# Causal attention: a new order of its opening, and query transfers issued by ScalarE

**Profiler page.** The page is one execution under the profiler, slowest core; times in us unless marked ns, Lnnn a source line. Parts: engine busy times, 40 slices in busy tenths (PEclk is TensorE's granted clock), DMA queues, the critical chain, the costliest instruction groups (busy, mean ns, idle before and its releaser), DMA issues. The chain is left out here.

```text
span 2384.6 us, 35169 instructions
## 1 busy us (share of the span) xinstructions
PE 2071.9 (87%) x10756; PEld 1200.7 (50%) x10756; DVE 1569.8 (66%) x1963; ACT 1386.7 (58%) x2099; POOL 647.8 (27%) x790
## 2 busy tenths in 40 slices
PE   5489999978999994578999999999999985569998
PEld 2368888866888883323333323323223333545555
DVE  4667777766777775467778878776666534645555
ACT  4367777756777773234666666776777762223443
POOL 3222422432242242321232120000000002056675
PEclk9589999978999997579999999999999996589999
DMA  3000000000000000100000000000000001078895
GB/s 81 0 1 0 0 0 0 0 0 0 0 0 0 0 0 12 30 11 15 14 14 8 14 13 3 8 1 8 8 8 7 8 8 34 10 168 168 170 165 112
DMA packets 54476, 65.59 MB, mean 28 GB/s; under 512 B 20035, under 2 KB 30947, under 8 KB 54371
## 3 DMA queue, kind: packets, MB, share of 16 engines
q1 hardware_dynamic: 53651, 64.10, 12.8%
q10 hardware_dynamic: 720, 0.13, 0.0%
HBM read 52.10 MB, written 2.36 MB: 23 GB/s over the span
## 5 line engine op out<-in xcount | busy, mean ns | idle before, releaser
L1389 DVE TENSOR_REDUCE ca.peaks<-ca.pM 128x2 f32<-128x1024 f32 (+3 forms) x576 | 627.9, 1132 | 281.4 <-PE ca.pM L1137 154.0
L1293 ACT ACTIVATE ca.probs<-ca.pS 128x512 f32<-128x512 f32 (+3 forms) x1152 | 591.1, 559 | 289.0 <-PE ca.pS L1156 208.4
L1156 PE MATMUL ca.pS<-ca.QT,ca.KT 99*128 99x512 bf16 (+3 forms) x1152 | 422.8, 372 | 48.2 <-ACT ca.probs L1293 30.5
L1137 PE MATMUL ca.pM<-ca.KT,ca.QT 96*128 96x512 bf16 (+3 forms) x1152 | 383.0, 373 | 38.3 <-DVE ca.peaks L1389 24.1
L571 ACT ACTIVATE ga.attn<-ga.pS 128x1024 f32<-128x1024 f32 x256 | 263.6, 1030 | 155.9 <-PE ga.pS L496 139.2
L720 DVE TENSOR_TENSOR ga.attn_lo<-ga.attn,ga.attn_hi 128x1024 fp32r<-128x1024 f32 x256 | 313.9, 1226 | 35.5
L1156 PEld LDWEIGHTS ca.pS<-ca.QT,ca.KT 99*128 99x128 bf16 x1152 | 110.3, 97 | 360.2 <-ACT ca.probs L1293 308.0
L1173 PE MATMUL ca.pO<-ca.probs,ca.VA 128*32 128x512 f32 (+3 forms) x2304 | 290.1, 576 | 0.0
L573 ACT ACTIVATE ga.attn<-ga.attn 128x1024 f32<-128x1024 f32 x256 | 271.7, 1061 | 30.1
L716 DVE CAST ga.attn_hi<-ga.attn 128x1024 fp32r<-128x1024 f32 x256 | 179.0, 699 | 165.6 <-ACT ga.attn L573 165.5
L1342 POOL TENSOR_TENSOR ca.squares<-all.XC 128x256 f32<-128x256 f32 x16 | 9.8, 613 | 780.7 <-DVE all.XC L1427 780.7
(11 more groups left out here) (244 smaller groups left out, 2913.8 us busy)
## 6 DMA issues: line engine op xcount, KB each, us to landing
ex.wb<-wd SPq DMA_DIRECT2D x96, 160.0 KB
ex.wb<-wd SPq DMA_DIRECT2D x48, 256.0 KB
ex.wb<-wd SPq DMA_DIRECT2D x32, 224.0 KB
ex.wb<-wd SPq DMA_DIRECT2D x80, 64.0 KB
tok.x<-x SPq DMA_DIRECT2D x16, 256.0 KB, 8.2
ca.QT<-ca.QP SPq DMA_DIRECT2D x32, 96.0 KB, 2.3
ca.QT<-ca.QP SPq DMA_DIRECT2D x32, 64.0 KB, 2.1
out<-all.H SPq DMA_DIRECT2D x16, 128.0 KB, 5.7
```

The lines of the kernel that those rows point to most:

```text
L1137: last = pe.matmul(pM[:, h, 0:keys], QT[0:STACK, n % 3, h, t * P:(t + 1) * P], KT[0:STACK, b, h // 2, c * CH:c * CH + keys], start=True, s ...
L1156: last = pe.matmul(pS[:, h % 2, q0:CH], KT[:, b, h // 2, (c * CT + t) * P:(c * CT + t + 1) * P], QT[:, n % 3, h, q0:CH], start=True, stop= ...
L1293: act.activation(probs[:, e % 2, hh, q0:CH], pS[:, hh % 2, q0:CH], ACT.Exp, scale=float(HD) ** -0.5).then_inc(probs_made, 1)
L1389: dve.tensor_reduce(peaks[:, t, 2 * k:2 * k + 2, c:c + 1].rearrange("p h c -> p (h c)"), pM[:, 2 * k:2 * k + 2, 0:keys], AX.X, ALU.max).th ...
```

**Old kernel.**

| | us |
|---|---|
| median of 3 runs | 2391.63 |
| lowest to highest | 2390.78 to 2399.55 |
| profiled execution | 2386.42 |
| its span | 2384.6 |

**Reference program.**

```python
x = embed(x)
h = x + gated_attention(layernorm(x))
z = layernorm(h)                       # the input of the block
n = rmsnorm(z, ln1_w)
q = (n @ wq.T).reshape(B, T, 4, 16).transpose(0, 2, 1, 3)
k = (n @ wk.T).reshape(B, T, 2, 16).transpose(0, 2, 1, 3)
v = (n @ wv.T).reshape(B, T, 2, 16).transpose(0, 2, 1, 3)
q = q * cos + rotate_half(q) * sin
k = k * cos + rotate_half(k) * sin
k, v = repeat(k, 2, axis=1), repeat(v, 2, axis=1)
scores = where(causal, einsum("bhtd,bhsd->bhts", q, k) / 4, -1e30)
y = einsum("bhts,bhsd->bhtd", softmax(scores), v)
z = z + y.transpose(0, 2, 1, 3).reshape(B, T, 64) @ wo.T
out = h + z + experts(rmsnorm(z, ln2_w))
```

**Change tried.** Its parts:

- `normed_input` scales only the rows of the first twelve tiles (three chunks). The factor is kept, and VectorE scales the other 52 tiles after the first rope, in `prepare_rest`, which also splits the output weights and fills the rest of `VA`.
- VectorE splits the projection weights before it fills the first part of `VA`, and TensorE waits for the split at the first projection and no longer at its start.
- The plan's three opening entries are in a new order: what was in the second and third is partly done in the first, ahead of the raw scores.
- The first three projections go to `pO`, so that turned blocks in `pX` need not wait for them; rows 1 and 2 are copied by ScalarE, and the first query stack is made by GpSimd.
- Every query block's six transfers into `QT` are issued by ScalarE right behind its copy to `QP`, and no longer by SyncE, which keeps keys and shifts.

```diff
--- before.py
+++ after.py
@@ -150,7 +150,8 @@
                    {"wraw": [P, QKV],
...
                     "cos": [P, BT, HD],
-                    "sin": [P, BT, HD]},
+                    "sin": [P, BT, HD],
+                    "inv_std": [P, TILES]},
                    [(name, half, d[source]) for half in (0, C)
...
                    [("cos", None, d["cos"]), ("sin", None, d["sin"])])
@@ -758,7 +759,7 @@
         m = Scope(nc, ctx, "ln")
...
         root = m.sb("root", [P, TILES])
-        inv = m.sb("inv", [P, TILES])
+        inv = next_weights["inv_std"]
         ms = m.sb("ms", [P, TILES])
...
         root_made = m.sem("root_made")
@@ -787,7 +788,7 @@
             chain.then(dve.tensor_tensor(ms[:], ms[:], inv[:], ALU.mult))
...
             dve.tensor_scalar(shifted[:], ms[:], RMS_EPS, None, ALU.add).then_inc(shifted_made, 1)
-            chain.then(dve.tensor_tensor(XC[:], XC[:], bcast(inv[:], 2, C), ALU.mult))
+            chain.then(dve.tensor_tensor(XC[:, 0:SCALED, :], XC[:, 0:SCALED, :], bcast(inv[:, 0:SCALED], 2, C), ALU.mult))
             dve.wait_ge(root_made, 2)
...
             chain.ready()
@@ -882,12 +883,11 @@
     raw = [(n, u) for n in range(last) for u in range(len(units_of(n)))]
...
     ahead = before_block(1)
-    plan = [(None, [], [("split", 0), ("split", 1), ("rows", 0), ("project", 0), ("rope", 0), ("stack", 0), ("rows", 1),
-                        ("project", 1), ("split", 2), ("keys", 0), ("query", 0)]),
-            (None, raw[:ahead], [("rope", 1), ("keys", 1), ("stack", 1), ("rows", 2),
-                                 ("query", 1), ("project", 2)]),
-            (None, raw[ahead:raws_before(0)], [("rope", 2), ("shift", 0), ("keys", 2), ("stack", 2),
-                                               ("split", 3)])]
+    plan = [(None, [], [("split", 0), ("split", 1), ("split", 2), ("rows", 0), ("project", 0), ("rope", 0), ("rows", 1), ("stack", 0),
+                        ("project", 1), ("keys", 0), ("rope", 1), ("query", 0), ("rows", 2),
+                        ("project", 2), ("stack", 1), ("keys", 1)]),
+            (None, raw[:ahead], [("query", 1), ("rope", 2), ("stack", 2)]),
+            (None, raw[ahead:raws_before(0)], [("shift", 0), ("keys", 2), ("split", 3)])]
     done = raws_before(0)
...
         for u in range(len(units_of(n))):
@@ -899,24 +899,36 @@
     return plan
-TURNED_BY_DVE = ("rows", "out", "y", "wo")
-TURNED_BY_ACT = ("project", "keys", "query", "shift")
+FIRST = 3
+SCALED = FIRST * CT
+TURNED = ("rows", "out", "y", "wo", "project", "keys", "query", "shift")
+def turned_by_dve(job):
+    return job[0] in ("out", "y", "wo") or job[0] == "rows" and not 0 < job[1] < FIRST
+def turned_in_output(job):
+    return job[0] == "project" and job[1] < FIRST
...
     PLAN = causal_plan()
-    TURNS = [job for _, _, jobs in PLAN for job in jobs if job[0] in TURNED_BY_DVE + TURNED_BY_ACT]
+    TURNS = [job for _, _, jobs in PLAN for job in jobs if job[0] in TURNED]
     TURN = {job: i for i, job in enumerate(TURNS)}
-    TAKEN = [sum((other[0] in TURNED_BY_DVE) == (job[0] in TURNED_BY_DVE) for other in TURNS[:i + 1])
-             for i, job in enumerate(TURNS)]
+    TAKEN = [sum(turned_by_dve(other) == turned_by_dve(job) for other in TURNS[:i + 1]) for i, job in enumerate(TURNS)]
     LASTN = len(BLOCKS) - 1
     ALL = before_block(LASTN + 1)
-    FIRST = 2
...
         m = Scope(nc, ctx, "ca")
-        wraw, woraw, ln1, cos, sin = (weights[name] for name in ("wraw", "woraw", "ln1", "cos", "sin"))
+        wraw, woraw, ln1, cos, sin, inv_std = (weights[name] for name in
+                                               ("wraw", "woraw", "ln1", "cos", "sin", "inv_std"))
         whi = m.sb("whi", [P, QKV], F32R)
...
         wohi = m.sb("wohi", [P, C], F32R)
@@ -985,6 +997,7 @@
         sums_made = m.sem("sums_made")
...
         pool_chain = m.sem("pool_chain")
+        rest_scaled = m.sem("rest_scaled")
         ones_made = m.sem("ones_made")
...
         keys_in = [m.sem(f"keys_in{i}") for i in range(2)]
@@ -995,7 +1008,7 @@
...
-            eng.wait_ge(taken_by_dve if TURNS[i][0] in TURNED_BY_DVE else taken_by_act, TAKEN[i])
+            eng.wait_ge(taken_by_dve if turned_by_dve(TURNS[i]) else taken_by_act, TAKEN[i])
...
             eng.wait_ge(turn_ready, TURN[job] + 1)
@@ -1051,13 +1064,11 @@
...
         def _(pe):
-            pe.wait_ge(weights.arrived, weights.count)
-            pe.wait_ge(split_done, 1)
             def turn_free(job):
-                i = TURN[job]
-                if i:
-                    wait_taken(pe, i - 1)
+                same = [i for i, other in enumerate(TURNS[:TURN[job]]) if turned_in_output(other) == turned_in_output(job)]
+                if same:
+                    wait_taken(pe, same[-1])
...
                 turn_free(("rows", p))
@@ -1068,9 +1079,13 @@
...
                 turn_free(("project", p))
+                wait_taken(pe, TURN["rows", p])
+                if p == 0:
+                    pe.wait_ge(split_done, 1)
+                out = pO if turned_in_output(("project", p)) else pX
                 for t in range(CT):
                     for w in (whi, wlo):
-                        last = pe.matmul(pX[:, t * QKV:(t + 1) * QKV], xT[:, p % 2, t * P:(t + 1) * P], w[:],
+                        last = pe.matmul(out[:, t * QKV:(t + 1) * QKV], xT[:, p % 2, t * P:(t + 1) * P], w[:],
                                          start=w is whi, stop=w is wlo)
...
@@ -1167,8 +1182,11 @@
                 c, t = units_of(n)[u]
...
                 pe.wait_ge(probs_made, 4 * e + 4)
-                if u == 0 and n:
-                    pe.wait_ge(o_copied, n)
+                if u == 0:
+                    if n:
+                        pe.wait_ge(o_copied, n)
+                    else:
+                        wait_taken(pe, TURN["project", FIRST - 1])
                 for h in range(NH):
...
                                      probs[:, e % 2, h, q0:CH], start=u == 0, stop=u == len(units_of(n)) - 1,
@@ -1222,13 +1240,6 @@
                         sp.dma_start(KT[at:at + PARTS - skip, b, k, c * CH:(c + 1) * CH],
...
-            def replicate_queries(n):
-                wait_taken(sp, TURN["query", n])
-                for h in range(2):
-                    for at, skip in RUNS:
-                        sp.dma_start(QT[at:at + PARTS - skip, n % 3, h:NH:2, :],
-                                     QP[h * PARTS:(h + 1) * PARTS - skip, n % 2, :, :]).then_inc(queries_in[n % 2], 16)
-
             def place_shift(n):
...
                 for h in range(NH):
@@ -1242,8 +1253,6 @@
                 for kind, *args in jobs:
...
                         replicate_keys(*args)
-                    elif kind == "query":
-                        replicate_queries(*args)
                     elif kind == "shift":
...
@@ -1255,7 +1264,7 @@
             def take_project(p):
...
                 act.wait_ge(fills_done, 1 if p < FIRST else 2)
-                qkv = pX[:].rearrange("p (t n) -> p t n", n=QKV)
+                qkv = (pO if turned_in_output(("project", p)) else pX)[:].rearrange("p (t n) -> p t n", n=QKV)
                 wait_ready(act, ("project", p))
...
                     act.wait_ge(products_made, 3 * (p - 1))
@@ -1264,6 +1273,12 @@
                 act.activation(qk[:, p % 2, :, :, :].rearrange("p t h e -> p t (h e)"), qkv[:, :, 0:ROPED],
...
+            def take_rows(p):
+                wait_ready(act, ("rows", p))
+                if p >= 2:
+                    wait_ready(act, ("project", p - 2))
+                act.activation(xT[:, p % 2, :], pX[:], ACT.Copy).then_inc(taken_by_act, 1)
             def take_keys(p):
...
                 if p >= 2:
@@ -1276,6 +1291,11 @@
                     wait_queries(act, n - 2)
...
                                ACT.Copy).then_inc(taken_by_act, 1)
+                wait_taken(act, TURN["query", n])
+                for h in range(2):
+                    for at, skip in RUNS:
+                        act.dma_start(QT[at:at + PARTS - skip, n % 3, h:NH:2, :],
+                                      QP[h * PARTS:(h + 1) * PARTS - skip, n % 2, :, :]).then_inc(queries_in[n % 2], 16)
...
                 wait_ready(act, ("shift", n))
@@ -1309,7 +1329,9 @@
                 elif jobs[0][0] == "out":
...
                 for kind, *args in jobs:
-                    if kind == "project":
+                    if kind == "rows" and not turned_by_dve((kind, *args)):
+                        take_rows(*args)
+                    elif kind == "project":
                         take_project(*args)
...
                         take_keys(*args)
@@ -1324,6 +1346,8 @@
...
                 b, c, tiles = chunk_of(p)
+                if p == FIRST:
+                    pool.wait_ge(rest_scaled, 1)
                 if p:
...
                 pool.tensor_tensor(hx[:], X2[:, tiles, :], bcast(inv_rms[:, tiles], 2, C), ALU.mult).then_inc(hx_made, 1)
@@ -1348,7 +1372,7 @@
```

(50 more changed lines are left out.)

**Outcome.** Run time went up by 2.5%.

The changed kernel takes 2452.84 us (median; 2450.84 to 2464.04), beside 2393.85 us for the kernel before in the same comparison. The ratio is 1.0251, with a 95% interval of 1.0219 to 1.0284: the change made the kernel slower by about 59 us.

The account below looks back on a forecast made before the run. It took a serial opening chain, then TensorE and ScalarE in lockstep two score buffers deep, as the bounds. Its terms, 2391.6 - 15 (opening) + 49 (ScalarE's issues), were written as 2425 us; forecast 2424, range 2388 to 2446.

Parts of the forecast that it names:

- both causes: Opening gains 15 us from its shortened serial chain; attention loses about 49 us because exponentials wait for ScalarE's query issues.
- the price of ScalarE's issues: In the attention, six ScalarE issues per query block delay exponentials, about 13 times 3.8, or 49 us.
- The gain of the opening: Ahead of the attention, shorter normalisation and fewer waits bring first scores from 998.99 to near 984: 15 us gained.
- the query issues no longer stand behind the key issues: In the opening, query transfers no longer queue behind 3.81 us of key issues; part of the 15 us gain.
- ScalarE's exponentials wait until its issues are over: In the attention, exponentials wait for six issues, 3.94 us on SyncE; the opposite, giving 2376 us, got no separate chance.
- Nothing hides the pause, and no engine has a backlog with which to catch up: In the attention, TensorE already waited 0.81 us after two scores ahead, so each 3.9 us pause costs in full.
- Thirteen times 3.8 us, or 49 us: Attention loss: of sixteen query blocks two lie in the opening; the others cost about 49 us, the earliest partly overlapping.

**Why the prediction was wrong.**

The prediction said 2424 us, between 2388 and 2446, slower. The kernel before took 2393.85 us and the changed one 2452.84. The direction, both causes and the size of the gain held; one term, the price of ScalarE's issues, was too small, and that put the time 7 us outside the range. (Its sum, 2391.6 - 15 + 49, is 2425.6; it was written as 2425 and forecast as 2424, which changes nothing.)

**The main cause of the outcome** is that ScalarE issues the six transfers of each query block in one piece ahead of its next exponentials. With the new opening kept and the issues given back to SyncE, the kernel took 2378.54 us, faster than before (ratio 0.9948); so the issues cost 74.3 us and the rest of the change gains about 13 us. Each piece of six stops TensorE for 4.4 to 5.3 us, thirteen times, and TensorE's clock falls behind each of these waits.

**The gain of the opening: right in size, one of its reasons wrong.** The new order of the steps ahead of the attention was forecast to gain 15 us, with the first raw scores at 959 us and the first scores near 984 us. From the start of the normalisation to the first scores the trace has 53.3 us where it had 67.5, so 14.2 us less; set off against the later start of that stage in this execution, raw scores began at 960.5 and scores at 984.8 us. The first projection came 6.1 us sooner, where some 7 were forecast. One reason given was wrong: that the query issues no longer stand behind the key issues bought nothing, since with SyncE issuing both the same stretch was 53.3 us too. On ScalarE the six issues held back its copy of the next turned rows by 4.23 us, and the raw scores began 29.0 us behind the start of the normalisation in both kernels. The gain is that of the other edits to the opening together; they were not timed one by one.

**ScalarE's exponentials wait until its issues are over: right.** In the kernel before, the next exponentials began 0.13 us ahead of SyncE's issues; the prediction took from this that on ScalarE they would have to wait. In the trace of the changed kernel ScalarE's first exponential behind the copy starts 4.01 us later, and the thirteen such pauses are 52.0 us together.

**Nothing hides the pause, and no engine has a backlog with which to catch up: right.** Before the change TensorE, with its two scores computed ahead, already waited 0.81 us at such a place; now it waits 4.77 us. Its waits for exponentials grew from 30.5 to 85.9 us. With the same issues spread over three units, one behind every second exponential, these waits were 32.6 us and the kernel took 2388.13 us: ScalarE has room for the issues, only not in one piece.

**Thirteen times 3.8 us, or 49 us: the step that failed.** As the length of the waits this was near (52.0 us), but the prediction put at nothing, and without a reason, what TensorE's clock does behind each wait. It priced all later work at the speed of before, where the granted clock had been 1.00 through the whole middle of the attention. In the changed kernel TensorE stood idle for 4.77 us at one of the thirteen places, and in the next 7 us it was busy all 7 at a granted clock of 0.56, so for the most part at the lower level of 1.2 GHz; the eight value matmuls there took 1.94 us and not 1.06. With idle matmuls put into each wait the clock stayed at 1.00 and the kernel took 2433.42 us; side by side on one chip the two kernels differed by 20.4 us (2460.40 and 2440.04). So of the 74.3 us some 55 are the waits and some 19 to 20 the slower clock behind them, about 1.5 us for each of thirteen. The traces split it alike: beside the kernel with SyncE's issues, TensorE is idle for 55.2 us more from the first scores to the last, and the same 5680 matmuls keep it busy for 21.9 us more. The sum with it would have been 2391.6 - 14 + 52 + 20 = 2450 us.

The Trainium skill, "TensorE: Matmul & The Clock Gate", section "HAM oscillation — how this bites in real kernels", describes a matmul kernel in which TensorE waits for transfers between bursts of matmuls and starts each burst at half rate. This trace agrees (granted clock 0.56 behind the wait, 1.00 ahead of it), here with ScalarE's exponentials as what is waited for.

The Trainium skill, "DMA: Bandwidth & Descriptors", section "Issuing engines are not separate DMA queues", says that starting transfers from several engines saves only sequencer time, "which is usually small relative to the DMA itself". Here an issue took 0.62 us (median) on ScalarE and a transfer 2.1 us from issue to landing; a piece of six issues held ScalarE for 3.9 us, longer than one landing, so in this loop the measurement decides against calling it small.

**Half of the issues.** With three of the six issues on ScalarE and three on SyncE the loss was not 26 us, the length of the shorter pauses, but about 46. In its trace 29.8 us of the longer attention are idle time of TensorE and 15.7 us slower matmuls: the clock fell behind nine of thirteen waits of 2.5 to 3.3 us. Halving a pause did not halve its second price.

**What stays open.** Why the clock fell behind some of the short waits and not behind others of the same length is not shown; with SyncE's issues it even fell once behind a wait of 1.92 us for VectorE, where in the kernel before it did not. The stage ahead of the opening, which has no edit, ended 4.9 and 5.7 us later in the two traces of the changed kernel than in that with SyncE's issues, and the cause of this is open, too.

**What to carry to other kernels.**

ScalarE, which feeds TensorE here in lockstep, two buffers deep, had no time for a batch of transfer issues, though it was busy for only 58% of the span. In such a loop, count the issues in one piece (here 3.9 us) against how far the consumer can run ahead, give them to an idle engine, or spread them into the gaps. When a change adds a wait on TensorE, price it twice: its length, and what the granted clock does in the microseconds behind it (here 1.5 us on top of 4.0). Do not count on a shorter wait to be free of the second price. And when two edits come together, time each alone: here the opening was worth 13 us and hid inside a loss of 59.

**What the runs showed of the hardware.**

- TensorE's granted clock fell behind a single idle stretch of 4.8 us, to a mean of 0.56 over the next 7 us, in a loop that kept TensorE 94% busy before the change; it fell behind all thirteen such stretches (4.4 to 5.3 us). Matmuls of no use in them (3.67 us of work in a stretch of 4.9 us) kept it at 1.00 and made the kernel 20.4 us shorter.
- Waits of 2.5 to 3.3 us in the same place lowered it too, behind nine of thirteen.
- An issue of an SBUF-to-SBUF transfer takes ScalarE as long as SyncE (median 0.62 and 0.60 us), and ScalarE ran no activation meanwhile: six issues of 3.87 us made a pause of 4.01 us.
